# Graph layer kernel: 24 of 40 weight-sum steps moved from the full-size products to the half-size ones, and the root weight loaded in one piece

**Profiler page.** The page is one execution under the profiler, slowest core; times in us unless marked ns, Lnnn a source line. Parts: engine busy times, 40 slices in busy tenths (PEclk is TensorE's granted clock), DMA queues, the critical chain, the costliest instruction groups (busy, mean ns, idle before and its releaser), DMA issues.

```text
span 1709.7 us, 21771 instructions
## 1 busy us (share of the span) xinstructions
PE 1650.6 (97%) x7674; PEld 1354.3 (79%) x7674; DVE 1031.2 (60%) x1535; ACT 657.6 (38%) x938; POOL 786.5 (46%) x674
## 2 busy tenths in 40 slices
PE   7999999999999999999999999999989987999997
PEld 6888888888888888888777787877868876888885
DVE  8574656567334242434389999999987777434300
ACT  2311111132221312121156656565664434555553
POOL 1002334586565656565556665665500003665543
PEclk9999999999999999999999999999989997999999
DMA  6229998714535344443598888889874535886754
GB/s 218 93 69 330 311 318 290 242 53 128 157 111 167 117 144 135 123 143 116 199 337 294 303 289 301 286 292 307 284 248 159 185 130 186 245 254 179 190 104 62
DMA packets 182648, 346.26 MB, mean 203 GB/s; under 512 B 25602, under 2 KB 84018, under 8 KB 182544
## 3 DMA queue, kind: packets, MB, share of 16 engines
q1 hardware_dynamic: 92544, 176.38, 30.7%
q0 software_dynamic: 46336, 126.51, 25.1%
q10 hardware_dynamic: 43664, 41.99, 7.5%
HBM read 243.69 MB, written 101.12 MB: 202 GB/s over the span
## 4 chain that ended last, share of the span: by engine, by line
PE 83%; DVE 8%; DMA 5%; issue 2%; ACT 1%; POOL 1%; DVEq 0%; POOLq 0%; SPq 0%; ACTq 0%
PE banks L2001 9%; PE banks L2005 9%; PE banks L2003 9%; PE banks L1905 6%; PE banks L1907 6%; PE banks L1906 6%; PE banks L2042 4%; PE banks L2043 4%; PE banks L2022 3%; PE banks L2023 3%; PE banks L2024 3%; PE banks L2237 3%; PE banks L2239 3%; PE banks L2238 3%; DMA gathered<-Y,edges 2%; PE banks L2104 2%
## 5 line engine op out<-in xcount | busy, mean ns | idle before, releaser
L1827 POOL DMA_INDIRECT gathered<-Y,edges x184 | 237.1, 1288 | 153.1 <-PE banks L2043 132.1
L1792 POOL DMA_INDIRECT SORTED<-edges,place_at x167 | 202.8, 1214 | 189.4 <-DMA SORTED<-edges,place_at 147.8
L935 ACT ACTIVATE ghi<-gathered,edge_w 128x1024 fp32r<-128x1024 f32 x184 | 210.9, 1151 | 142.6 <-DMA gathered<-Y,edges 95.3
L1415 DVE SCALAR_TENSOR_TENSOR glo<-gathered,edge_w,ghi 128x1024 fp32r<-128x1024 f32 x184 | 236.0, 1283 | 23.9 <-ACT ghi L935 23.6
L1803 POOL DMA_INDIRECT edge_w<-INV,edges x184 | 180.6, 982 | 128.0 <-DMA edge_w<-INV,edges 103.7
L1905 PE MATMUL banks<-whi,xhi 128*128 128x512 f32 x480 | 191.1, 398 | 0.6 <-DVE xlo L1254 0.6
L1907 PE MATMUL banks<-whi,xlo 128*128 128x512 f32 x480 | 187.9, 391 | 0.0
L1906 PE MATMUL banks<-wlo,xhi 128*128 128x512 f32 x480 | 187.7, 391 | 0.0
L880 ACT ACTIVATE ring_hi<-raw_chunk 128x512 fp32r<-128x512 f32 x140 | 83.3, 625 | 256.9 <-PE banks L2005 184.8
L2042 PE MATMUL banks<-ghi,sel 128*128 128x512 f32 x368 | 146.2, 397 | 12.1 <-DVE glo L1415 11.7
L2001 PE MATMUL banks<-ring_hi,xhi 128*128 128x512 f32 x400 | 155.9, 390 | 0.0
(11 more groups left out here) (373 smaller groups left out, 3479.5 us busy)
## 6 DMA issues: line engine op xcount, KB each, us to landing
raw<-in_L_ffn_w SPq DMA_DIRECT2D x24, 1024.0 KB, 9.5
t_set<-in_L_gnn_weight ACTq DMA_DIRECT2D x80, 256.0 KB, 6.3
TW<-t_set ACTq DMA_DIRECT2D x80, 256.0 KB, 4.3
raw_chunk<-TW SPq DMA_DIRECT2D x80, 256.0 KB, 2.8
Y<-y_out SPq DMA_DIRECT2D x60, 256.0 KB, 4.5
raw_chunk<-in_L_gnn_weight SPq DMA_DIRECT2D x60, 256.0 KB, 3.0
Y<-half_v SPq DMA_DIRECT2D x50, 256.0 KB, 2.4
w_stage<-in_L_gnn_weight SPq DMA_DIRECT2D x22, 512.0 KB, 5.9
```

Source lines behind the costliest of these rows:

```text
L935: nc.scalar.activation(ghi[:, t % HR], gath[t % GR][:], ACT.Copy, scale=edge_w[:, t:t + 1]).then_inc(g_hi, 1)
L1415: v.scalar_tensor_tensor(glo[t % GR][:], gath[t % GR][:], edge_w[:, t:t + 1], ghi[:, t % HR].bitcast(F32), ALU.mult, ALU.subtract).then_in ...
L1792: nc.gpsimd.indirect_dma_start(out=SORTED, out_offset=bass.IndirectOffsetOnAxis(ap=place_at[:, c:c + 1], axis=0), in_=entry[:, c], in_offs ...
L1827: nc.gpsimd.indirect_dma_start(out=gath[t % GR][:], out_offset=None, in_=Y, in_offset=bass.IndirectOffsetOnAxis(ap=edges[:, t, 0:1], axis= ...
```

**Starting point.**

| what | value |
|---|---|
| time, median of 3 (lowest to highest) | 1708.7 us (1708.13 to 1710.19) |
| time of the profiled execution | 1711.44 us |
| its span in the trace | 1709.7 us |
| TensorE, VectorE, ScalarE, GpSimd busy | 97%, 60%, 38%, 46% |
| granted TensorE clock, mean | 0.988 |
| chain that ended last, TensorE's share | 83% |
| relations 0 to 2 end, half-size products begin | 362 us |
| half-size products end | 842 us |
| TensorE's waits on `ring_lo` from 100 to 860 us | one, of 1.0 us |
| TensorE's waits on `glo` from 100 to 860 us | one, of 3.4 us |

**Reference program.**

```python
out = x @ root + bias
for r in range(weight.shape[0]):            # R = 8, x is (1250, 1024), weight[r] (1024, 1024)
    mask = (edge_type == r).astype(x.dtype)
    sums = jax.ops.segment_sum(msgs * mask[:, None], dst, num_segments=n)
    cnt = jax.ops.segment_sum(mask, dst, num_segments=n)
    out = out + (sums / jnp.maximum(cnt, 1.0)[:, None]) @ weight[r]
```

**Change tried.** 16 steps stay in relations 1 and 2, one at each turn where there were two. The other 24 are made in products 3 to 26, one in each, in `t_pair`, two sets of 4 KB. The ring has six chunks in place of eight, and `t_pair` takes the 8 KB. The third and fourth chunk of the next product are split only once the last tile of this product has used the chunk in their place. The four quarters of root are loaded together at the start of the last product, into 16 KB of their own; before, two were loaded late in the product before the last and two after those were split. In the last product, VectorE's sums of tiles stand ahead of root's low parts.

```diff
+        UNITS = 6
+        unit_at = [OFF_W0 + 4 * KB * i + (8 * KB if i >= 2 else 0) for i in range(UNITS)]
+        t_pair = nc.alloc_sbuf_tensor_at("t_pair", [P, 2, 2, 2, TQ], F32, offset=OFF_W0 + 8 * KB)
+        def unit(c):
+            return (c - KH * SN) % UNITS
+        root_raw = nc.alloc_sbuf_tensor_at("root_raw", [P, KC, HALF], F32, offset=OFF_W1)
-        T_STEPS = 8 * (R - R0)
+        T_EARLY, T_STEPS, T_FROM = 16, 8 * (R - R0), 2
...
                 for n in range(SN):                                   # SyncE
-                    ahead = [c for c in range(KH * (n + 2) - 1, KH * (n + 3) - 1) if KH * 3 - 1 <= c < KH * SN]
                     for i in range(TR):
-                        if i < len(ahead):
-                            load_raw(ahead[i])
+                        for ahead in ((5, 6), (7,), (), (8,), ())[i]:
+                            if UNITS + raw_n <= KH * n + ahead < KH * SN:
+                                load_raw(KH * n + ahead)
                         if n == SN - 1 and i == 0:
-                            load(R0, 0, 2)
-                            load(R0, 0, 3)
+                            sp.wait_ge(tile_done, TR * (SN - 1))
+                            for q in range(4):
+                                load(R0, 0, q, True)
                         store_quarter(n, i)
-                        if n == SN - 2 and i == 2:
-                            sp.wait_ge(hy_out[0], 16 * 3 * (R - R0))
-                            sp.wait_ge(hy_out[1], 16 * 2 * (R - R0))
-                            sp.wait_ge(q_lo, KH * SN)
-                            load(R0, 0, 0, True)
-                            load(R0, 0, 1, True)
...
                 def t_turn(g):                                        # ScalarE
-                    for m in (2 * g - 2, 2 * g - 1):
-                        if m < T_STEPS:
-                            t_store(m)
-                    for m in (2 * g + 2, 2 * g + 3):
-                        if m < T_STEPS:
-                            t_load(m)
+                    if g - 1 < T_EARLY:
+                        t_store(g - 1)
+                    if g + 3 < T_EARLY:
+                        t_load(g + 3)
...
+                    if n >= 1 and k >= 2:
+                        act.wait_ge(w_free, 2 * (n - 1) + k - 1)
-                    nc.scalar.activation(ring_hi[n % 2][:, k], raw[:, c % raw_n], ACT.Copy).then_inc(q_hi, 1)
+                    nc.scalar.activation(ring_hi[unit(c)][:], raw[:, c % raw_n], ACT.Copy).then_inc(q_hi, 1)
...
                 for n in range(SN):
+                    t_next, t_last = (T_EARLY + n - T_FROM - a for a in range(2))
                     for i in range(TR):
-                        if 1 <= n < SN - 1 and i < KH:
-                            chunk_hi(KH * (n + 1) + i)
+                        if 1 <= n < SN - 1 and i in (0, 2):
+                            chunk_hi(KH * (n + 1) + i // 2)
+                        if i == 3 and T_EARLY <= t_last < T_STEPS:
+                            t_store(t_last)
+                        if i == 3 and T_EARLY <= t_next < T_STEPS:
+                            t_load(t_next)
+                        if n < SN - 1 and i == 4:
+                            chunk_hi(KH * (n + 1) + 2)
+                            chunk_hi(KH * (n + 1) + 3)
...
                 for n in range(SN):                                   # VectorE
                     for i in range(TR):
-                        if 3 <= n < SN - 1 and i < KH:
-                            chunk_lo(KH * (n + 1) + i)
-                        if n == SN - 1 and i < 3:
-                            for q in ((0, 1), (2,), (3,))[i]:
-                                root_low(q)
+                        if 3 <= n < SN - 1:
+                            for k in ((0,), (), (1,), (), (2, 3))[i]:
+                                chunk_lo(KH * (n + 1) + k)
                         if n % 7 >= 2:
                             sum_tile(n, i)
+                        if i == 1 and T_EARLY <= T_EARLY + n - T_FROM - 1 < T_STEPS:
+                            t_make(T_EARLY + n - T_FROM - 1)
+                        if n == SN - 1:
+                            for q in ((), (), (0,), (1, 2), (3,))[i]:
+                                root_low(q)
...
+                            if i == TR - 1 and k < 2:                 # TensorE
+                                ins.then_inc(w_free, 1)
```

More of the change, by code:

```diff
@@ L231, in build_program @@
         raw = nc.alloc_sbuf_tensor_at("raw_chunk", [P, raw_n, HALF], F32, offset=OFF_STAGE)
[L232 to L235, removed]
+        UNITS = 6
+        unit_at = [OFF_W0 + 4 * KB * i + (8 * KB if i >= 2 else 0) for i in range(UNITS)]
+        ring_hi = [nc.alloc_sbuf_tensor_at(f"ring_hi{i}", [P, HALF], F32R, offset=o) for i, o in enumerate(unit_at)]
+        ring_lo = [nc.alloc_sbuf_tensor_at(f"ring_lo{i}", [P, HALF], F32R, offset=o + 2 * KB) for i, o in enumerate(unit_at)]
+        t_pair = nc.alloc_sbuf_tensor_at("t_pair", [P, 2, 2, 2, TQ], F32, offset=OFF_W0 + 8 * KB)
+        def unit(c):
+            return (c - KH * SN) % UNITS
         whi3 = nc.alloc_sbuf_tensor_at("whi3", [P, KC, HALF], F32R, offset=OFF_W0)
         wlo3 = nc.alloc_sbuf_tensor_at("wlo3", [P, KC, HALF], F32R, offset=OFF_W1)
+        root_raw = nc.alloc_sbuf_tensor_at("root_raw", [P, KC, HALF], F32, offset=OFF_W1)
         def quarter(x, a, b):
@@ L263, in build_program, with t_place @@
         pool_moves = [n + (ET // 2 if i < 2 else 0) for i, n in enumerate(LISTED)] + [2] + [0] * (5 - LF)
-        T_STEPS = 8 * (R - R0)
-        t_stored = [16 + 64 * len(range(i, T_STEPS, TS)) for i in range(TS)]
+        T_EARLY, T_STEPS, T_FROM = 16, 8 * (R - R0), 2
+        t_stored = [16 + 64 * len(range(i, T_EARLY, TS)) for i in range(TS)]
+        def t_place(m):
+            if m < T_EARLY:
+                return t_set[:, m % TS], t_moved[m % TS], 16 + 64 * (m // TS)
+            n = m - T_EARLY
+            return t_pair[:, n % 2], t_moved[n % 2], t_stored[n % 2] + 64 * (n // 2)
         t_made, x21_moved = sem("t_weights_made"), sem("x21_moved")
@@ L282, in staged @@
                 return (stage[:, q], w_in[q], 16) if q < 2 else (w_early[:, q - 2], raw_in[q - 2], raw_first[q - 2])
+            if r == R0:
+                chunks = len(range((q - 2) % raw_n, KH * SN, raw_n))
+                arrived, count = (w_in[q], 16 * 4 * R0) if q < 2 else (raw_in[q - 2], 16 * (chunks + 1) + raw_first[q - 2])
+                return root_raw[:, 2 * q:2 * q + 2], arrived, count
             return stage[:, q % 2], w_in[q % 2], 16 * (r * 4 + h * 2 + q // 2)
@@ L601, in relation @@
                                     load_raw(c)
-                            if last and h == 1 and j < 8:
+                            if last and h == 1 and j < UNITS:
                                 load_raw(raw_n + j)
@@ L611, in load_raw @@
                             sp.wait_ge(t_moved[i], t_stored[i])
+                    s = n // 7
+                    if s >= T_EARLY // 8 and (n % 7, k) == (2, 0):
+                        for i in range(2):
+                            sp.wait_ge(t_moved[i], t_stored[i] + 64 * 4 * (s + 1 - T_EARLY // 8))
                     sp.dma_start(raw[:, c % raw_n], right(n, k)).then_inc(raw_in[c % raw_n], 16)
@@ L637, in _ @@
                 for n in range(SN):
-                    ahead = [c for c in range(KH * (n + 2) - 1, KH * (n + 3) - 1) if KH * 3 - 1 <= c < KH * SN]
                     for i in range(TR):
-                        if i < len(ahead):
-                            load_raw(ahead[i])
+                        for ahead in ((5, 6), (7,), (), (8,), ())[i]:
+                            if UNITS + raw_n <= KH * n + ahead < KH * SN:
+                                load_raw(KH * n + ahead)
                         if n == SN - 1 and i == 0:
-                            load(R0, 0, 2)
-                            load(R0, 0, 3)
+                            sp.wait_ge(tile_done, TR * (SN - 1))
+                            for q in range(4):
+                                load(R0, 0, q, True)
                         store_quarter(n, i)
-                        if n == SN - 2 and i == 2:
-                            sp.wait_ge(hy_out[0], 16 * 3 * (R - R0))
-                            sp.wait_ge(hy_out[1], 16 * 2 * (R - R0))
-                            sp.wait_ge(q_lo, KH * SN)
-                            load(R0, 0, 0, True)
-                            load(R0, 0, 1, True)
                 def load3(g, q):
                     n = 4 * (g - 1) + q
-                    if n < 2:
+                    if n == 0:
                         sp.wait_ge(w_lo, R0 * 8 + 4)
+                        sp.wait_ge(hy_out[0], 16 * 3 * (R - R0))
+                        sp.wait_ge(hy_out[1], 16 * 2 * (R - R0))
                     if n >= 2:
@@ L835, in relation @@
                             if last and h == 1:
-                                if j < 8:
```

(57 more changed lines are left out.)

**Estimate beforehand.** TensorE was taken to bound both stages that the change touches. 1708.7 - 1 (ring) + 0.5 (smaller ring) - 1 (end of the products) gave about 1707.2 us, range 1702.5 to 1713 us.

**Effect.** Slower: a run takes 0.96% more time than it did.

The changed kernel took 1726.11 us, the median of three (1723.29 to 1726.68), against 1708.7 us: a ratio of 1.0096, with a 95% interval from 1.0073 to 1.0119. It is slower by about 17 us. The execution that was profiled is the fastest of the three, 1723.29 us with a span of 1721.5 us, while that of the kernel before took 1711.44 us, above all three of its timed runs. So the two traces are only 11.8 us apart.

The account below looks back on a forecast made before the run.

Parts of the forecast that it names:

- TensorE bounds both stages: TensorE is busy for all of 200 to 300 us and 600 to 700 us, the stages the change touches.
- thinner DMA returns nothing there: In relations 1 and 2 crowded DMA costs TensorE nothing; thinning it returns at most one wait of 1.0 us.
- The 1 us for the wait on the ring: Thinner DMA in relations 1 and 2 returns at most TensorE's one wait on the ring: -1 us.
- The ring of six chunks costs TensorE up to 0.5 to 1 us: In the products, splitting the third chunk later loses at most 1 us; +0.5 us in the sum.
- With the sums ahead of root's low parts the end of the products gets about 1 us better: At the end of the products, the last tile's store may start 0.5 to 1 us sooner: -1 us.
- the fall of the clock: From 800 to 900 us the kernel before has a clock of 0.97, put at some 3 us.
- the forecast's small terms: The terms of the sum: -1 us (ring), +0.5 us (smaller ring), -1 us (end of the products).
- I take the two to cancel: On GpSimd, the scatter ends earlier and the gathers of counts get slower; together taken as no change.
- The rival that was named, the late chain at 1717 us: Gathers of counts slow down, GpSimd's copies 10 us late hold the gather of Y; slower by over 0.2%: chance 0.19.

**Why the prediction was wrong: the two effects on GpSimd's chain do not cancel.**

The kernel was forecast at 1707.2 us (1702.5 to 1713), and took 1726.1.

**TensorE bounds both stages, thinner DMA returns nothing there: right. The 1 us for the wait on the ring: right by luck.** From 200 to 300 us the DMA share fell from 0.93 to 0.52, and TensorE ran 502 matmuls as before. The wait of 1.0 us on a split chunk is gone, as forecast, but not because DMA is thinner. It never stood in the crowded relations 1 and 2; it stood at 391.8 us, in the half-size products, with a DMA share of 0.30 from 385 to 392 us:

```profile
391.83 0.50 PE L2001 MATMUL banks<-ring_hi,s2hi 128*128 128x512 f32 x1 [0.99 <-DVE ring_lo L1283]
```

VectorE wrote that low part from 391.1 us on, once ScalarE had written the high part (390.6 us) and an operation of 2.8 us on VectorE had ended. The wait is gone also where all 40 steps were made early again and DMA was at 0.93 as before, and it stayed where the ring was left at eight chunks, so it went with the ring of six.

**The ring of six chunks costs TensorE up to 0.5 to 1 us: no wait of that kind is seen.** From 600 to 700 us there are 443 matmuls in both kernels, and in the changed one TensorE waits for no chunk. Its price lies elsewhere, on GpSimd, where the forecast put none. With all 40 steps made early again, the ring and root left as changed, the kernel took 1715.9 us, 6.7 us above the kernel before, with the gathers of counts at 1.78 us each and GpSimd last.

**With the sums ahead of root's low parts the end of the products gets about 1 us better: the store came sooner, but no time was gained by it.** The last tile's sum ended at 840.3 us in place of 843.3. With root's part of the change alone put into the kernel before, it ended at 840.5 us, the gather of Y was issued 2.9 us sooner, and the first edge matmul came no sooner (856.8 us against 856.1): the kernel took 1708.7 us, as before. The 3 us that the forecast saw in the fall of the clock did not come back either: in that kernel the clock stayed at 1.00 through the restart. With 40 of the 184 gathers of counts left out of both kernels, so that GpSimd's chain is out of the way, the changed kernel took 1706.5 us and the one before 1708.7. These 2.3 us look like the 1.5 us of the forecast's small terms, but the two sets of runs overlap, and no run shows that they come from those terms. In the table of the kernel before, 842 us as the end of the products is too late: their last matmul starts at 839.2 us there, and at 838.0 us in the changed kernel.

**"I take the two to cancel": this is the step that failed.** GpSimd's chain is the scatter of the edge list, then 184 gathers of counts, the bias and nine copies, and it ended only 1.2 us ahead of the last store. The prediction saw that the scatter would end earlier and that the gathers would get slower, and put the sum of the two at zero without working it out. It counted nothing for the ring of six on that chain. Measured in the profiles, the gathers began 35.6 us earlier (482.5 us, not 518.1) and needed 1.96 us each in place of 1.66, which over 183 steps is 56.0 us. The net is 20.4 us late at the last gather. The bias load and nine copies then took another 19.9 us to the gather of Y at 861.5 us, 14.6 us later than before. TensorE had made all the root work that stands ahead of the first edge tile (54 matmuls, so 18 steps and not 16) by 851 us and stood still for 18.0 us, where it had been 3.4: that is the main cause of the slower kernel. It then restarted at half the clock (matmuls 0.43 us apart for 5.5 us, then 0.23), but so it had before the change (for 6.3 us), so the clock is not what the two traces differ by. Removing 40 gathers of counts from the changed kernel (which leaves the weights of the last 40 edge tiles at zero), everything else kept, took it from 1726.1 to 1706.5 us; the same edit moved the kernel before from 1709.2 to 1708.7. Those 19.6 us are more than the 17 lost; in the changed kernel without them the clock does not fall at the restart either.

The rows of the kernel before had a warning of the size. GpSimd made 38 indirect transfers in 100 us at a DMA share of 0.93, so 2.63 us each, and 61 at 0.42, so 1.64 us each. The added 75 GB/s, 132 to about 207 (206 measured), is a share of about 0.65, and a straight line between the two gives an estimate of 2.1 us. The trace has 49 in 100 us, 2.04 us each. That the two are so near is in part luck: the 38 are scatters and the 61 are gathers, and the measured pace holds also what the ring of six adds. With the measured start and pace, about 126 gathers at 2.04 us from 482 to 740 us and the last 58 at 1.6 us, the last would have come at about 832 us, 11 us late, without any of what follows.

**The rival that was named, the late chain at 1717 us, was the right mechanism and too small.** It assumed 10 us of delay; the last gather was 20.4 us late and the gather of Y 14.6. What is above 10 fits root's loads. Before, the last gather was issued at 821.2 us and the loads began at 822.3; in the changed kernel the loads began at 825.9 us, and five steps after 825 us took 3.3 us each, which against 1.6 us is 8 us more. A late chain runs into the next burst and becomes later. This is read from the traces; no run took the loads away from the end of the gathers. Loading root in the old way did not cure that (1729.7 us, interval of the ratio 1.007 to 1.0135 against 1.0073 to 1.0119 for the changed kernel), and root's part alone in the kernel before changed nothing (1708.7 us), where the gathers are over at 811 us and root's loads begin at 827.2.

So the whole loss goes through one chain, but how it splits is less firm. By medians it is about 10 us for the 24 moved steps (1726.1 against 1715.9 with all steps early) and about 7 us for the rest of the change; root alone has none of the 7 in the kernel before. By the traces of the same two kernels the moved steps start the gathers 30.6 us sooner and slow them from 1.75 to 1.93 us, which nearly cancels, and the ring of six with its new timing, 1.66 to 1.75 us or some 17 us, is the larger part. The median is of ten runs from 1710.4 to 1728.8 us, and the trace is of one of 1719.6 us. Which part of the ring's new timing slows the gathers stays open: loading the chunks one by one rather than in pairs brought 1713.2 us, which fits a price on bunched loads but is within the noise, and nothing else was tried.

The Trainium skill says in "DMA: Bandwidth & Descriptors", section "Issuing engines are not separate DMA queues", that transfers started by the scalar, sync and gpsimd engines run on the same 16 DMA engines and interleave. The traces agree: with ScalarE's queue adding 32 transfers between 600 and 700 us, the landing of GpSimd's gathers went from 2.8 to 3.9 us.

**What to carry to other kernels.**

An engine that is 46% busy can be as critical as the one at 97%, if it hangs on the latency of small serial DMAs. Before traffic is moved from a stage where it disturbs nobody, list who issues dependent DMAs in the stage that receives it, and how far that chain's end is from the next common wait (here 1.2 us). Where two effects on such a chain go against each other, multiply both by their counts from the rows of either stage, and look what burst a late chain will meet at its end.

**What the runs showed of the hardware that was not expected.**

- The pace of small indirect gathers falls well before the DMA engines are full: 1.56 us from one to the next (32 in 50 us) at a DMA share of 0.31, 1.64 us at 0.42 and 2.04 us at 0.64.
- The pace differs at equal bytes. From 600 to 700 us the kernel before has 132 GB/s and 61 gathers; the changed one with all steps early has 130 GB/s and 57. Two more kernels with the old ring have 60 and 62, and one more with the new ring and the steps early has 58.
- GpSimd's copies of 128x1024 float32 took 0.99 us each while VectorE stood idle (8.90 us for nine), and the last four in the kernel before 1.50 us each (5.98 us), beside VectorE's sums and splits. The slow ones are those that overlap the end of the products.
